# 16-expert stages on three PSUM pairs, with weighing and down products further behind and a first body that only gates

## The edit

`up1` gets a third PSUM pair and a third silu buffer (`UPS`), so it waits for the gating three units before. The sums of the down products share one bank (6), and the coefficients' transposes and the transposes back move to bank 7. The gated units get nine buffers; weighing stands four units behind the gating (`W_LAG`), the down product six behind the up product (`D_LAG`). In the first body nothing is weighed and only the shared expert's down product runs; the second body weighs two units per unit in its first four, and runs the down products that are left. The norm, router and copies change their places in the program order. The split weights are made in the first 16-expert stage alone and kept through the scan, whose small row tensors take over the `staged` buffers. In the scan one TensorE product group moves ahead of another, and one ScalarE call moves by a line.

```diff
-            ne, IT, LAG1 = NE1, PAIRS + 1, 3
+            ne, IT, W_LAG, D_LAG = NE1, PAIRS + 1, 4, 6
+            if not gate_parts:
+                gate_parts.extend(view(P, 2 * IT * P, F32R, ctx)... for _ in range(2))
+            gh, gl = gate_parts
+            UPS, TMPS, HIDS = 3, 9, 4
+            FIRST_DOWNS = ((), (-8, -7), (-6, -5), (-4, -3), (-2,), (-1,))
...
             def up1(b, j):
-                if b == c0 and j in (0, 2):
+                if mixed(n) and b == c0 and j in (0, 2):
-                need(nc.tensor, s["gated"], t - 1)
+                need(nc.tensor, s["gated"], t - UPS + 1)
...
             def gate1(v, b, j):
+                if old_b >= 0:
+                    need(v, s["down_done"] if old_j == 0 else s["weighed"], ...)
-                need(v, s["weighed"], PAIRS * b + (j - 2 if j > 2 else 1 - j))
...
-                nc.tensor.matmul(bank[4 + b % 2][:], w, hid[t % 4][:], ...)
+                nc.tensor.matmul(bank[6][:], w, h, ...)
...
             def tensor(t):
                 for b in range(c0, end):
                     for j in range(IT):
                         up1(b, j)
-                        if j >= LAG1:
-                            down1(b, j - LAG1)
-                        elif b > c0:
-                            down1(b - 1, IT - LAG1 + j)
-                        if b == c0 and j == 0:
-                            coef_pe(b)
-                        if b == c0 and j == 1:
-                            norm_pe(f0 + c0 + 1)
-                        if j == (2 if b == c0 else 0) and b + 1 < end:
+                        if b == c0:
+                            if j == 2:
+                                coef_pe(b)
+                            if j == 3:
+                                nc.tensor.wait_ge(s["ct_sb"], b + 1)
+                                norm_pe(f0 + b + 1)
+                            if j == 4:
+                                router_pe(b + 1)
+                            if j == 6:
+                                down1(IT * b)
+                            if j == 7:
+                                coef_pe(b + 1)
+                            if j == 8:
+                                nc.tensor.wait_ge(s["ct_sb"], b + 2)
+                                norm_pe(f0 + b + 2)
+                            continue
+                        if j == 7:
+                            back_pe(b - 1)
+                        for t_ in FIRST_DOWNS[j] if b == c0 + 1 and j < D_LAG else (j - D_LAG,):
+                            down1(IT * b + t_)
+                        if j == 0 and b + 1 < end:
                             router_pe(b + 1)
                         if j == 6 and b + 1 < end:
                             coef_pe(b + 1)
-                        if j == 7 and b > c0:
-                            back_pe(b - 1, min(b + 2, end))
                         if j == 8 and ahead(b):
+                            nc.tensor.wait_ge(x_upd, u0 + b)
                             norm_pe(f0 + b + 2)
...
             def scalar(c):
-                g_hi_act(0)
-                g_hi_act(1)
+                if mixed(n):
+                    g_hi_act(0)
+                    g_hi_act(1)
...
+                        else:
+                            if j == 0 and ahead(b - 1):
+                                norm_act(f0 + b + 1, (b + 1) % 2)
+                            if j == 7 and b + 1 < end:
+                                coef_act(b + 1)
+                            if j == 6:
+                                sum1(b - 1)
                         silu1(b, j)
-                        if j == 4 and b > c0:
-                            sum1(b - 1)
-                        if j == 6 and ahead(b):
+                        if j == 7 and ahead(b):
                             xn_act(f0 + b + 2, (b + 2 - c0) % B)
-                        if j == 7 and b + 1 < end:
-                            coef_act(b + 1)
-                        if j == 8 and ahead(b):
-                            norm_act(f0 + b + 2, b % 2)
...
             def vector(v):
                         gate1(v, b, j)
+                        if b == c0 + 1 and j < W_LAG:
+                            weigh1(v, IT * c0 + 2 * j + 1)
+                            weigh1(v, IT * c0 + 2 * j + 2)
+                        elif b > c0:
+                            weigh1(v, IT * b + j - W_LAG)
+                        if b == c0:
+                            if j == 4:
+                                chain = router_a(v, b + 1)
+                            if j == 5:
+                                router_b(chain)
+                                router_c(v, b + 1, chain)
...
+                        if j == (4 if b > c0 else 5 if mixed(n) else 3) and b + 2 < end:
+                            arrive(v, b + 2 - c0)
-                        if j == 4 and ahead(b):
+                        if j == (6 if b == c0 else 5) and ahead(b):
                             norm_a(v, f0 + b + 2, ...)
-                        if j == 8 and b > c0:
+                        if j == 7 and b > c0:
                             back_dve(v, b - 1)
...
             # in the scan
-            in8, mean8, u8, decay8, state8 = (view(B, T) for _ in range(5))
+            in8, mean8 = (staged[0][0:B, k, :] for k in range(2))
+            u8, decay8 = (staged[1][0:B, k, :] for k in range(2))
+            state8 = mean8
```

More of the change, by code:

```diff
@@ L1012, in moe1_phase @@
             new_phase()
+            if not gate_parts:
+                gate_parts.extend(view(P, 2 * IT * P, F32R, ctx).rearrange("p (k j m) -> p k j m", k=2, j=IT) for _ in range(2))
+            gh, gl = gate_parts
             coefB = [view(P, PAIRS * T).rearrange("p (e t) -> p e t", e=PAIRS) for _ in range(2)]
             coefT = view(NE1, T)
-            silu, tmp, acc = ([view(P, T) for _ in range(2)] for _ in range(3))
-            hid = [view(P, T) for _ in range(4)]
+            UPS, TMPS, HIDS = 3, 9, 4
+            FIRST_DOWNS = ((), (-8, -7), (-6, -5), (-4, -3), (-2,), (-1,))
+            acc = [view(P, T) for _ in range(2)]
+            silu = [view(P, T) for _ in range(UPS)]
+            tmp = [view(P, T) for _ in range(TMPS)]
+            hid = [view(P, T) for _ in range(HIDS)]
             xh, xl = ([view(P, T, F32R) for _ in range(2)] for _ in range(2))
-            gh, gl = (view(P, 2 * IT * P, F32R).rearrange("p (k j m) -> p k j m", k=2, j=IT) for _ in range(2))
             coef_rows = nc.dram_tensor(f"p{n}_coef_rows", (ne, T), F32, kind="Internal").ap()
@@ L1024, in moe1_phase @@
             z, q, r, sel, th = (m[:, :, 0:ne] for m in (lg, rt_a, rt_b, rt_c, rt_th))
+            end = c0 + B
             def router_pe(b):
@@ L1073, in coef_pe @@
                 nc.tensor.wait_ge(s["coef_ready"], rt0 + b + 1)
-                need(nc.tensor, s["ct_sb"], b)
-                if b - c0 > 2:
-                    nc.tensor.wait_ge(x_upd, u0 + b - 2)
                 for i in range(TILES):
-                    last = nc.tensor.transpose(bank[6][0:ne, i * P:(i + 1) * P], coef[:, i, 0:ne], ident[:])
+                    last = nc.tensor.transpose(bank[7][0:ne, i * P:(i + 1) * P], coef[:, i, 0:ne], ident[:])
                 last.then_inc(s["ct_ps"], 1)
@@ L1083, in coef_act @@
                 need(nc.scalar, s["row_saved"], 16 * b)
-                nc.scalar.copy(coefT[:], bank[6][0:ne, :]).then_inc(s["ct_sb"], 1)
+                nc.scalar.copy(coefT[:], bank[7][0:ne, :]).then_inc(s["ct_sb"], 1)
             BC = 16 * HALVES
@@ L1142, in up1 @@
                     nc.tensor.wait_ge(s["xl_ready"], b + 1)
-                if b == c0 and j in (0, 2):
-                    nc.tensor.wait_ge(s["g_lo"], 2 * occ + j // 2 + 1)
-                need(nc.tensor, s["gated"], t - 1)
+                if mixed(n) and b == c0 and j in (0, 2):
+                    nc.tensor.wait_ge(s["g_lo"], j // 2 + 1)
+                need(nc.tensor, s["gated"], t - UPS + 1)
                 for k in range(2):
-                    last = hi_lo(bank[2 * (t % 2) + k][:], gh[:, k, j, :], gl[:, k, j, :], xh[b % 2][:], xl[b % 2][:], True, True)
+                    last = hi_lo(bank[2 * (t % UPS) + k][:], gh[:, k, j, :], gl[:, k, j, :], xh[b % 2][:], xl[b % 2][:], True, True)
                 last.then_inc(s["up_ready"], 1)
@@ L1152, in silu1 @@
                 nc.scalar.wait_ge(s["up_ready"], t + 1)
-                nc.scalar.activation(silu[t % 2][:], bank[2 * (t % 2)][:], ACT.Silu).then_inc(s["silu_done"], 1)
+                need(nc.scalar, s["gated"], t - UPS + 1)
+                nc.scalar.activation(silu[t % UPS][:], bank[2 * (t % UPS)][:], ACT.Silu).then_inc(s["silu_done"], 1)
             def gate1(v, b, j):
                 t = IT * b + j
+                old_b, old_j = divmod(t - TMPS, IT)
                 v.wait_ge(s["silu_done"], t + 1)
+                if old_b >= 0:
+                    need(v, s["down_done"] if old_j == 0 else s["weighed"], t - TMPS + 1 if old_j == 0 else PAIRS * old_b + old_j)
```

(112 more changed lines are left out.)

18 lines of the change are left out of this document (7 added, 11 removed).

## What the kernel has to compute

```python
def _L1_ffn_ref(x, router_w, gate_w, up_w, down_w, shared_gate_w, shared_up_w, shared_down_w):
    shared_out = silu(x @ shared_gate_w) * (x @ shared_up_w) @ shared_down_w
    router_probs = softmax(x_flat @ router_w, axis=-1)
    topk_probs, topk_idx = top_k(router_probs, 2)
    coeff = einsum('tk,tke->te', topk_probs, one_hot(topk_idx, 16))
    for g, u, d, c in experts:              # 16 of them, hidden width 64
        routed += (silu(x_flat @ g) * (x_flat @ u)) @ d * c[:, None]
    return routed + shared_out

x = x + 0.5 * _L1_ffn_ref(_layernorm(x), ...)   # every token goes through all 16 experts
x = x + _L1_attn_ref(_layernorm(x), ...)        # the scan
x = x + 0.5 * _L1_ffn_ref(_layernorm(x), ...)
```

## Baseline

| | |
|---|---|
| time before, median of 3 runs | 1638.91 us (1633.76 to 1639.1) |
| profiled execution, own time | 1636.92 us |
| its span | 1635.2 us |
| mean granted TensorE clock | 0.91 |
| TensorE busy | 1263.7 us, 77% of the span |
| VectorE busy | 1174.4 us, 72% |
| ScalarE busy | 855.3 us, 52% |
| first 16-expert stage, first up product | 1056.7 us |
| second 16-expert stage, first up product | 1415.7 us |
| last up product begins | 1625.59 us |

### Its profile

How to read it: one execution, slowest core, us unless ns; L and a number is a source line. 1 busy time by engine, 2 the same in 40 slices (tenths; PEclk the granted TensorE clock), 3 DMA queues, 4 the chain that set the end, 5 groups by cost and what they waited for, 6 DMA issues and landing times.

```text
span 1635.2 us, 19686 instructions
## 1 busy us (share of the span) xinstructions
PE 1263.7 (77%) x6193; PEld 731.3 (45%) x6193; DVE 1174.4 (72%) x2510; ACT 855.3 (52%) x1336; POOL 484.3 (30%) x619
## 2 busy tenths in 40 slices
PE   4109997466788888888835999388988888799898
PEld 3107885222222222222224888265655445466565
DVE  5608996468899999999355998467676564776765
ACT  4207774343577768777744777133333467333332
POOL 6763332773000012122254333443430120210100
PEclk9999998676799989999876999689899999899999
DMA  7442221252111111110132221153534011044344
GB/s 263 110 115 70 91 78 58 72 150 77 44 40 31 36 34 48 41 42 17 37 91 80 78 78 65 52 115 81 117 79 105 8 31 22 20 86 95 63 104 104
DMA packets 85907, 119.73 MB, mean 73 GB/s; under 512 B 17828, under 2 KB 39812, under 8 KB 85804
## 3 DMA queue, kind: packets, MB, share of 16 engines
q1 hardware_dynamic: 77612, 101.68, 23.6%
q0 software_dynamic: 8192, 16.79, 3.7%
HBM read 80.13 MB, written 35.39 MB: 71 GB/s over the span
## 4 chain that ended last, share of the span: by engine, by line
PE 47%; DVE 21%; POOL 11%; ACT 8%; issue 7%; DMA 4%; SPq 1%; DVEq 0%; POOLq 0%; ACTq 0%
PE bank L1724 6%; POOL xs_rows L547 6%; DVE shared L1664 5%; PE pair L698 5%; PE pair L696 5%; PE pair L697 5%; PE pair L1181 3%; ACT shared L1714 3%; PE pair L1706 3%; PE pair L1658 3%; PE pair L1103 2%; PE pair L1105 2%; PE pair L1104 2%; DVE x_res L285 2%; POOL staged L272 2%
## 5 line engine op out<-in xcount | busy, mean ns | idle before, releaser
L1664 DVE TENSOR_REDUCE shared<-pair 128x2 f32<-128x1024 f32 x256 | 305.0, 1217 | 25.4 <-PE pair L1658 22.6
L1714 ACT ACTIVATE shared<-pair 128x1024 f32<-128x1024 f32 x256 | 258.8, 1023 | 85.0 <-PE pair L1706 84.8
L742 DVE TENSOR_TENSOR shared<-shared 128x512 fp32r<-128x512 f32 x184 | 175.3, 953 | 30.4 <-ACT shared L732 27.2
L1153 ACT ACTIVATE shared<-pair 128x512 f32<-128x512 f32 x144 | 85.7, 595 | 201.9 <-PE pair L1105 201.8
L547 POOL DMA_INDIRECT xs_rows<-shared,slots x128 | 133.0, 1039 | 133.9 <-ACT shared L1714 80.8
L1103 PE MATMUL pair<-shared 128*128 128x512 f32 x288 | 153.1, 532 | 15.4 <-DVE shared L1164 15.1
L1164 DVE TENSOR_TENSOR shared<-shared,pair 128x512 f32<-128x512 f32 x128 | 87.5, 684 | 107.7 <-ACT shared L1153 104.6
L696 PE MATMUL pair<-shared 128*128 128x512 f32 x368 | 153.1, 416 | 0.0
L1724 PE MATMUL bank<-shared 128*9 128x512 f32 x1024 | 143.9, 636 | 8.8 <-ACT shared L1714 8.7
L726 ACT ACTIVATE shared<-pair,shared 128x512 f32<-128x512 f32 x184 | 126.8, 691 | 43.2 <-PE pair L698 37.6
L272 POOL DMA_INDIRECT staged<-ys_rows,slots x128 | 130.6, 1020 | 62.0 <-issue 36.5
(11 more groups left out here) (319 smaller groups left out, 2284.2 us busy)
## 6 DMA issues: line engine op xcount, KB each, us to landing
shared<-p_coef_rows SPq DMA_DIRECT2D x64, 512.0 KB, 8.1
shared<-xs_rows SPq DMA_DIRECT2D x46, 256.0 KB, 2.8
ys_rows<-shared SPq DMA_DIRECT2D x46, 256.0 KB, 2.0
xs_rows<-shared SPq DMA_DIRECT2D x1, 5888.0 KB, 22.3
staged<-in_L_ffn_w SPq DMA_DIRECT2D x16, 256.0 KB, 4.6
shared<-in_L_ffn_w SPq DMA_DIRECT2D x16, 256.0 KB, 3.7
p_q_parts<-shared SPq DMA_DIRECT2D x8, 384.0 KB, 2.7
p_k_parts<-shared SPq DMA_DIRECT2D x8, 384.0 KB, 3.0
```

The lines of the kernel that those rows point to most:

```text
L742: nc.vector.tensor_tensor(hl[u % RING][:], hid[u % RING][:], hh[u % RING][:], ALU.subtract).then_inc(s["dve_done"], 1)
L1664: nc.vector.tensor_reduce(mneg[:, i, 2 * c:2 * c + 2], pair_of("max", b, m)[:], AX_X, ALU.max, negate=True).then_inc(s["mx_read"], 1)
L1714: nc.scalar.activation(probs[st % 2][:, 2 * p:2 * p + 2, :], pair_of("exp", b, 2 * st + p)[:], ACT.Exp, scale=scale).then_inc(s["exp_done" ...
```

## A guess before measuring

The prediction took TensorE to set the pace in both 16-expert stages. Its terms, -30 (waits), -3 (tails), +2.2 (first bodies) and +1 (second body), made about -30 us: 1608 us, range 1596 to 1622 us.

## On the chip

Faster: a run takes 2.5% less time than it did.

| | before | after |
|---|---|---|
| median | 1638.12 us (1633.76 to 1639.1, 4 runs) | 1597.73 us (1590.7 to 1598.3, 4 runs) |
| profiled execution's span | 1635.2 us | 1595.8 us |
| mean granted clock | 0.910 | 0.917 |

The ratio is 0.9749, with a 95% interval of 0.9716 to 0.9781: 40.4 us faster. The forecast was 1608 us, from 1596 to 1622.

A forecast was written before the change was run, and what follows sets the result against it.

The forecast's parts named there:

- Bodies two to eight: Both 16-expert stages, from the second body on: 30 of TensorE's 34.4 us of waits for gating and coefficient copy gained.
- the third PSUM pair: Up products in both stages: may start one unit earlier, about 2.2 us more slack against a longest wait of 1.8 us.
- the copy of the coefficients changing places with a silu: ScalarE, both stages: copy goes ahead of the silu it followed, removing waits of 8.6 and 4.1 us before transposes back.
- the copy no longer shares a bank with the transposes back: PSUM banks, both stages: coefficient copy and transposes back were to be separated; no size of its own given.
- 21 us of work per body: First stage: the new order puts VectorE near 21 us of the 22 us body, so 30 of 34.4 us is counted.
- The clock: TensorE ran at half clock at the start of the stage; nothing was counted for a change of that.
- The first bodies: Gate-only body of each stage stalls at its last unit for the norm: 2.5 us lost in first, 0.3 us gained in second.
- The second body: Second body of the stages: it must weigh for two, 1 us more lost.
- The tails: End of each stage: six downs left instead of three keep TensorE busy during the last weighing, about 1.5 us gained per stage.
- The rival: First-body stalls halve the clock for 20 us, costing 10 us per stage; gating waits return: about 1648 us, slower chance 0.03.

## Afterwards

### Why the kernel got faster, and where the prediction missed

**The main cause is ScalarE's program order.** Once per body ScalarE normalises the rows of a later sequence, and that call waits for statistics that VectorE and GpSimd make late. Before, it stood ahead of the silu of unit 7 and of the copy of the router's coefficients, and ScalarE idled up to 4.5 us in front of it while TensorE came to need both. With these two calls put in their new order in the old kernel, and nothing else changed, it took 1605.5 us, 33.0 of the 40.4 us, and TensorE's stops before the transposes back, 21.3 us before, were gone; this was with two PSUM pairs, the old lags and the old first body. With VectorE's statistics moved by one unit as well it took 1600.6 us, 37.5 us; the intervals of these two overlap, so the third call is not shown to help. The interval of the latter and that of the whole change overlap as well, so nothing else in the change is shown to add to it.

Two things were not run: the old kernel with the normalisation alone moved, and the changed kernel with the normalisation back in front of that silu. How much of its old stop the new buffers would have caught is therefore open. They did not catch the smaller one: with the copy alone put back behind the silu, the changed kernel stopped 1.2 us in each of twelve bodies and took 1607.8 us, 10 us more.

The Trainium skill (PSUM — Partial Sum Buffer, Engine vs sequencer instructions) says that ScalarE's queue is strictly first in, first out. The trace agrees: the silu of unit 7 began at 1172.46 us, right behind the normalisation that had begun at 1170.91 us, though its own up products had been done by 1170.9 us.

**Bodies two to eight.** The prediction took 30 us of TensorE's 34.4 us of waits as gained. Idle time there fell by 27.6 us, from 35.5 to 7.9 us, so the size was nearly right. The reasons were not. It gave 15 us of them to the third PSUM pair. With two pairs in the changed kernel the time was 1597.8 us against 1597.7, and the waits for the gating 1.8 us; with the lags alone undone it was 1597.7 us, with pairs and lags both undone 1601.4 us. It gave the rest to the copy of the coefficients changing places with a silu. That move alone, in the old kernel, gained 10.8 us of time and left 12.9 of 21.3 us of stops, because the call that waits stood ahead of both. This is the step that failed: a wait named "for the copy" was taken for a wait made by the call next to the copy, when the normalisation, with up to 4.5 us of ScalarE's idle time ahead of it, was the source. The prediction names the normalisation nowhere in these bodies. It also has it that the copy no longer shares a bank with the transposes back; both use bank 7 in the changed kernel, as both used bank 6 before. VectorE, put at 21 us of work per body of the first stage, was busy 126.7 us in seven bodies, 18 us each. TensorE waited for it 7.1 us in all, not for gating but for the sum's addition that empties bank 7, a wait that the prediction did not have. That the waits went all the same, and the time fell inside the forecast range, owes something to luck: the change had moved the normalisation too.

**The clock.** The prediction counted nothing for it. In bodies two to eight the granted clock rose from 0.95 and 0.98 to 0.99, in the first and second stage. The shortfall of the mean clock times the length of the stretch was 12.8 us before and 3.2 us after, an estimate of 10 us won back, which is as much as the time came out under the forecast. TensorE's busy time for equal work fell by 14 us (10.4 us, and 3.4 us of down products more in these bodies); the 4 us between are not traced to a cause.

The Trainium skill (TensorE: Matmul & The Clock Gate, HAM oscillation) tells of the same pattern, waits between bursts of products that set the engine back to half rate again and again; there the waits are for transfers. By its formula, time at the low rate times one half, a mean of 0.95 over 186 us makes an estimate of 9 us lost in the old kernel's first stage. The trace agrees in size: for equal work TensorE was busy 9.6 us less in the changed kernel's first stage.

The counterpart is the old kernel with its statistics one unit later: the stops before the transposes back grew from 21.3 to 46.1 us, those for the gating fell from 14.2 to 6.6 us, and the clock fell to 0.91 and 0.94. That is a net 17 us of waits, and by the same shortfalls an estimate of 17 us of clock; it took 33.7 us more than before.

**The first bodies.** Predicted: the gate-only body stalls at its last unit for the third sequence's norm, 2.5 us lost in the first stage and 0.3 us gained in the second. The stalls are there, 6.71 and 4.35 us, and for the reason given: in the first stage ScalarE idled 7.12 us for the statistics, then ran the normalisation, and TensorE went on 0.5 us behind it, when the coefficients' copy that stood behind it was done. Set against the five further down products owed (4.3 us), the first body cost 3.7 us in the first stage and gained 1.0 us in the second. Right in kind, each within 1.2 us. (By the starts that the prediction gave, its own terms are 2.4 us lost and 0.5 us gained, which changes nothing.)

**The second body**: 1 us was to be lost to weighing for two. It shortened by 3.3 and 3.0 us, with two down products (1.7 us) more in it; so no loss is seen; the weighing was not tried by itself.

**The tails**: predicted 1.5 us gained per stage. The tail grew from 6.6 to 8.8 us and does three more down products of 0.86 us, so 0.35 us was gained. With the old lags it was 6.2 us with the three down products of before, so the gain is not the lag's.

**The rival** held that the stall in the first body would bring another 20 us at half clock per stage, and the waits for the gating would come back. After the 6.71 us stall the products were at half speed from 1088.9 to 1092.3 us, and back at full by 1093.3 us; no wait for the gating was left.

**Not explained by the change**: the first stage began 2.2 us earlier and the stretch through the scan took 2.7 us more. With the changed scan the stretch took 125.5 to 133.7 us in five profiles, with the old one 130.8 to 138.3 us in five, so neither can be laid to the scan's edits; they were not tried by themselves.

### What to carry to other kernels

Look for a call that idles in front of a late input and ask what stands behind it in the same queue: the wait shows on another engine, under the name of the last link. Moving such a call behind the work that others need can be worth more than another buffer, and a deeper buffer can be checked by taking it away again. What feeds the call is not to be moved later by itself: with the statistics one unit later and the call where it was, this kernel took 33.7 us more, while the call moved without them gave 33.0 us.

### What the runs showed of the hardware

Stops of TensorE cost more than their length when the clock falls behind them. In the changed kernel it stopped 2.95 us in the second stage's first body and ran at half clock for the next 2.6 us; after 4.42 us in the old kernel with the statistics one unit later, and after 6.71 us in the changed one, the products behind the stop took 0.63 instead of 0.39 us. Stops of 1.2 us, six in each stage with the copy late in the changed kernel, left the mean at 0.99; there TensorE's waits grew from 7.9 to 14.8 us and the time by 10 us. A stop of 1.84 us did both: in the kernel before the clock fell 1.0 us behind one, in the old kernel with the copy alone moved it did not fall behind one of the same length that ended at 1171.15 us. So the length of one stop doesn't settle it, and what does is left open.
